# Graph attention layers of a message-passing kernel: sums in batches of three per PSUM bank with one signal each, and the next group's softmax head in five pieces between them

## The chip, the core and the metric

The kernel runs on one core of a Trainium2 chip. The metric is the device time of one execution in microseconds. Engine names: PE is TensorE, DVE is VectorE, ACT is ScalarE, POOL is GpSimd, SP is SyncE, which here only issues DMAs.

## What is computed

Four graph operations follow each other, each with a residual, on 6250 nodes and 206250 edges sorted by destination. The change touches the third, three graph attention layers with four heads of 32 channels. Cut to what matters:

```python
def _gat_layer(x, src, dst, W_i, a_src_i, a_dst_i, b_i):
    n = x.shape[0]
    h = (x @ W_i).reshape(n, H, C)
    es = jnp.einsum('nhc,hc->nh', h, a_src_i)
    ed = jnp.einsum('nhc,hc->nh', h, a_dst_i)
    e = es[src] + ed[dst]
    e = jnp.where(e > 0, e, NEG_SLOPE * e)
    m = jax.ops.segment_max(e, dst, num_segments=n)
    p = jnp.exp(e - m[dst])
    denom = jax.ops.segment_sum(p, dst, num_segments=n)
    alpha = p / denom[dst]
    msg = alpha[:, :, None] * h[src]
    out = jax.ops.segment_sum(msg, dst, num_segments=n)
    return out.reshape(n, H * C) + b_i
...
for i in range(L):
    x = jax.nn.elu(_gat_layer(x, src, dst, W[i], att_src[i], att_dst[i], bias[i]))
```

The fourth operation needs per-node sums and maxima of 48 edge attributes. The kernel computes these running scans ("edge scans") inside the first two attention layers, beside their other work.

## The kernel before

Edges are cut into slots of 128 that touch one tile of 128 nodes each. A group is 32 slots (`GROUP`), a layer has 52 groups (`NG`), in a loop of 26 pairs (`PAIRS`); the two groups of a pair use the two halves `b` of the buffer `gathered`. Each engine runs its own program in order; semaphores tie them. For one group:

- **POOL** issues 32 indirect DMAs (L612), one for each slot: 128 rows of `row_table` (132 weighted features and 4 source scores) into `gathered`. The 32 stand in four quarters of 8 (`ROUND`); before each quarter POOL waits on `att.summed` until the sums of the same quarter two groups earlier, which read the same buffer, are done.
- **DVE, the head**: it adds destination scores (L1704) and, once the whole group has landed, source scores (L1708, L1711); then segment maxima: two scans of 32x512 (L1717, L1719), the carries between slots (L1723 to L1729), two more scans (L1745, L1747), the shift by the maximum (L1752). **PE** transposes between these steps (L1092, L1097, L1099, L1103, L1109) and spreads a scale (L1116); **ACT** takes the exponentials.
- **The sums**: for each slot k DVE weighs 128x132 rows with the probabilities (L1772), PE multiplies them with a 0/1 matrix `pick` (L1124, a sum, recorded as two matmuls), and DVE adds the result into the node tile in `acc` (L1442), four slots behind the weighing (`LEAD`). The sums go round four PSUM banks, one slot in each, with one signal for every slot. An add waits until the add before it has completed, since both may hit one tile.
- In between: the edge scans (L1454, L1456, two pairs for a group, after k = 6 and 26) with their transposes on PE, the building of `pick_t` (L1688) from destination rows, a DMA of 1 MB that SP issues (L480), and its products for the next group's destination scores on PE (L1059), four slots after every fourth sum. ACT builds the `pick` matrices for the next group by quarters.

So the head of a group stands in one piece ahead of its sums, and PE is held for the head's steps in that time:

```python
for k in range(GROUP + LEAD):
    if k < GROUP:
        ...
    if k >= LEAD:
        add_sum(slot, 2 * GROUP + n * NS + slot, FREE_BANKS + n * NS + slot, k - LEAD)
```

After each layer a stage normalises the sums and makes the next `row_table`; POOL's first gather of the next layer waits for it.

## Time and profile before

| what | value |
|---|---|
| time, median of 3 runs | 9807.83 us (9803.92 to 9807.9) |
| profiled execution | 9812.77 us |
| its span, first to last instruction | 9811.0 us |
| busy: PE, DVE, ACT, POOL | 61%, 65%, 36%, 55% of the span |
| mean granted PE clock | 0.702 of full speed |
| groups in three layers | 156, 4992 gathers, 4992 sums |

Busy shares are means over stages with different limits. What an engine's time is worth in a stage is seen from which wait ends last there.

### The profile page before, as it was taken

To read this page: it belongs to the slowest core of one execution; us is meant where nothing else is said; L and a number is where in the kernel's file an instruction comes from. 1 tells how busy PE (TensorE), PEld (TensorE's weight loads), DVE (VectorE), ACT (ScalarE), POOL (GpSimd) and SP (SyncE) were. 2 spreads that over 40 slices of the span, in tenths; PEclk is the share of its full clock that TensorE was granted. 3 is DMA by queue.
4 is the path that set the end of the run, shared out by engine and by line. 5 is a ranking of instruction groups with operands and counts; after the bars stand their busy time and mean duration, and the time that the engine had idled before them with its cause. 6 is when DMAs were issued, how large, how long until landed. Compare 5 with 4: busy or idle time off the path is not lost.

```text
span 9811.0 us, 171249 instructions
## 1 busy us (share of the span) xinstructions
PE 5963.1 (61%) x35242; PEld 4579.8 (47%) x35243; DVE 6419.3 (65%) x22148; ACT 3532.6 (36%) x7849; POOL 5408.7 (55%) x5179
## 2 busy tenths in 40 slices
PE   4999987999555555555545555555544444444446
PEld 3666664666444444444434444444433333433334
DVE  7999983111377777777757777777755666666666
ACT  3555540000244344334434333433433333333334
POOL 1000000001477777777657777777767777777771
PEclk9999998999655565656655555565655666666668
DMA  3333333553144444444334444444432333233331
GB/s 99 131 128 127 131 138 118 190 190 138 55 118 114 116 118 118 113 118 120 101 84 118 114 116 118 117 114 118 119 74 80 82 82 82 78 82 82 82 82 41
DMA packets 608149, 1065.83 MB, mean 109 GB/s; under 512 B 331714, under 2 KB 455651, under 8 KB 561715
## 3 DMA queue, kind: packets, MB, share of 16 engines
q1 hardware_dynamic: 224884, 624.56, 17.9%
q0 software_dynamic: 163136, 355.34, 15.9%
q10 hardware_dynamic: 219648, 81.82, 3.2%
q14 instruction: 460, 3.77, 0.1%
q8 instruction: 21, 0.34, 0.0%
HBM read 798.39 MB, written 262.88 MB: 108 GB/s over the span
## 4 chain that ended last, share of the span: by engine, by line
POOL 31%; DVE 24%; PE 22%; issue 15%; DMA 4%; DVEq 3%; ACT 1%; POOLq 0%; ACTq 0%; SPq 0%
POOL arena L612 31%; PE bank L908 8%; PE bank L1124 6%; DVE arena L1415 6%; DVE arena L1413 5%; DMA arena<-row_table,staged_idx 3%; DVEq L1174 2%; DVE x_mem L1456 1%; DVE arena L1719 1%; DVE arena L1747 1%; DVE arena L1745 1%; DVE arena L1717 1%; DVE acc L1442 1%; PE bank L1071 1%; PE bank L1092 1%
## 5 line engine op out<-in xcount | busy, mean ns | idle before, releaser
L612 POOL DMA_INDIRECT arena<-row_table,staged_idx x4992 | 5137.3, 1029 | 1626.7 <-issue 1588.6
L1124 PE MATMUL bank<-arena 128*128 128x136 f32 x9984 | 2463.6, 396 | 590.7 <-DVE acc L1442 370.1
L1124 PEld LDWEIGHTS bank<-arena 128*128 128x128 f32 x9984 | 1984.7, 271 | 806.6 <-issue 562.9
L767 ACT ACTIVATE pick_dist<-col,dst_local 128x128 bf16<-128x128 f32 x5088 | 1555.1, 388 | 1813.7 <-PE bank L1124 1732.4
L1442 DVE TENSOR_TENSOR acc<-acc,bank 128x136 f32 x4992 | 1473.6, 295 | 674.0 <-PE bank L1124 399.5
L908 PE MATMUL bank<-arena 128*128 128x385 bf16 (+1 forms) x9898 | 1760.5, 327 | 49.5 <-DVE arena L1558 33.0
L1772 DVE TENSOR_TENSOR arena<-arena 128x132 f32<-128x132 f32 x4992 | 1394.7, 290 | 2.5
L560 POOL TENSOR_TENSOR arena<-acc,node_stat 128x896 f32 x14 | 24.6, 1757 | 2289.8 <-POOLq L572 1326.8
L908 PEld LDWEIGHTS bank<-arena 128*128 128x128 bf16 x9898 | 958.4, 98 | 608.4 <-DVE arena L1558 33.3
L1092 PE MATMUL bank<-ident,arena 128*32 128x128 f32 x624 | 160.6, 412 | 1298.7 <-DVE arena L1711 1298.7
L708 ACT CAST arena<-bank 128x784 bf16<-128x784 f32 x800 | 663.4, 830 | 615.1 <-PE bank L933 610.8
L1415 DVE TENSOR_SCALAR arena<-keys_bf,arena 128x196 bf16<-128x196 bf16 x3200 | 878.7, 275 | 0.0
L1413 DVE TENSOR_SCALAR arena<-keys_bf,arena 128x128 bf16<-128x128 bf16 x3200 | 825.9, 258 | 15.6 <-issue 15.6
L770 ACT ACTIVATE arena<-pick_dist,ones 128x1024 f32<-128x1024 bf16 x636 | 730.3, 1148 | 46.7
L1092 PEld LDWEIGHTS bank<-ident,arena 128*32 128x32 f32 x624 | 66.6, 129 | 1332.3 <-DVE arena L1711 1312.8
L793 ACT ACTIVATE arena<-arena 128x128 f32<-128x128 f32 x156 | 48.3, 310 | 1587.9 <-DVE arena L1752 1587.9
L1059 PEld LDWEIGHTS bank<-dst_parts,arena 128*128 128x128 bf16 x5088 | 471.7, 109 | 313.6 <-issue 212.0
L1059 PE MATMUL bank<-dst_parts,arena 128*128 x5088 | 544.0, 182 | 114.0 <-DVE arena L1688 44.8
L1109 PE MATMUL bank<-ident,arena 32*128 32x32 f32 x624 | 94.0, 287 | 691.9 <-DVE arena L1747 691.9
L1708 DVE TENSOR_TENSOR arena<-arena 128x128 f32<-128x128 f32 x156 | 61.2, 392 | 660.4 <-DMA arena<-row_table,staged_idx 656.8
L933 PE MATMUL bank<-arena 128*128 128x196 bf16 x3200 | 408.4, 249 | 63.1 <-DVE arena L1415 60.0
L1109 PEld LDWEIGHTS bank<-ident,arena 32*128 32x128 f32 x624 | 77.6, 209 | 701.0 <-issue 701.0
(347 smaller groups left out, 6093.1 us busy)
## 6 DMA issues: line engine op xcount, KB each, us to landing
arena<-dst_rows SPq DMA_DIRECT2D x159, 1024.0 KB
cell_rows<-arena SPq DMA_DIRECT2D x100, 1568.0 KB, 5.2
arena<-cell_rows SPq DMA_DIRECT2D x100, 1568.0 KB, 6.5
arena<-row_table,staged_idx POOLq DMA_INDIRECT x4992
edge_stats<-x_mem ACTq DMA_DIRECT2D x416, 192.0 KB, 3.1
x_mem<-in_edge_attr SPq DMA_DIRECT2D x208, 192.0 KB
x_mem<-segment_flags SPq DMA_DIRECT2D x416, 96.0 KB
arena<-change_rows SPq DMA_DIRECT2D x312, 64.0 KB
```

Of the source, the lines that this page charges most:

```text
L612: pool.indirect_dma_start(gathered[:, at, :], None, table, bass.IndirectOffsetOnAxis(staged_idx[:, at:at + 1], 0)).then_inc(att_gathered[n ...
L708: nc.scalar.copy(out_cells[:, u * UNIT:(u + 1) * UNIT, :, :], pair[:, :, 0:CELLS].rearrange("p s (j d) -> p s j d", d=SUB)).then_inc(d0.ke ...
L767: nc.scalar.activation(pick_dist[:, k, :], col_index[:, :], ACT.Abs, scale=-1.0, bias=dst_local[:, bass.ds(slot + k, 1)])
L770: nc.scalar.activation(pick[:, where:where + ROUND, :], pick_dist[:, :, :], ACT.Relu, scale=-1.0, bias=ones[:, 0:1]).then_inc(att.picked, 1)
L908: mm = pe.matmul(bank[:, 4 + b, 0:width], cell_mem[f][:, j * P:(j + 1) * P], Hp[:, j, 0:width], start=j == 0, stop=j == NT - 1)
L933: mm = pe.matmul(bank[:, at_bank, at_col:at_col + CELLS], hot_src[:, r, :], hot_cell[:, r, :], start=True, stop=True)
L1059: mm = pe.matmul(bank[:, 2, k * PARTS * HEADS:(k + 1) * PARTS * HEADS], pick_t[:, k, :], dst_parts[:, bass.ds(at[k % 4], PARTS * HEADS)], ...
L1124: pe.matmul(bank[:, 4 + k % 4, 0:ROW], pick[:, k, :], gathered[:, b * GROUP + k, :], start=True, stop=True).then_inc(att.summed, 1)
L1413: dve.tensor_scalar(hot_src[:, s % RING, :], keys_bf[:, 0:P], now[:, f % 2, 1, s:s + 1], None, ALU.is_equal)
L1415: hot = dve.tensor_scalar(hot_cell[:, s % RING, :], keys_bf[:, :], now[:, f % 2, 0, s:s + 1], None, ALU.is_equal)
L1442: dve.tensor_tensor(row, row, bank[:, 4 + k % 4, 0:ROW], ALU.add).then_inc(att.added, 1)
L1772: dve.tensor_tensor(part_rows, part_rows, prob[:, :, k].unsqueeze(2).to_broadcast([P, HEADS, HW]), ALU.mult).then_inc(att.weighted, 1)
```

## The change

1. Sums are made in twelve batches for a group, eight of three slots and four of two (`BATCH_ENDS`), each batch side by side in one bank, over three banks (`SUM_BANKS`). One signal for a batch replaces one for each slot, in both directions between DVE and PE; the adds of a batch follow each other, two batches behind the weighing.
2. The head of group g+1 is cut into five pieces (`score_edges`, `first_scans`, `carries`, `last_scans`, `shift_scores`) which DVE runs between the batches of group g. PE's transposes for them stand between its batches, in bank 7. The last pair of a layer stands outside the loop.
3. POOL's waits on `att.summed` count batches. A quarter waits for the batch that holds its last slot: batches 2, 5, 7 and 11 (`LAST_BATCH`).
4. SP loads destination rows, flags and masks a group further ahead; PE makes the destination scores of group g+2 in two halves (`score_half`); ACT waits for the quarters of a group in the same way, and takes the next head's exponentials ahead of the last quarter's picks.

```diff
-LEAD = 4
+LEAD = 2
+BATCH_ENDS = (0, 3, 6, 9, 12, 15, 18, 21, 24, 26, 28, 30, 32)
+SUM_BANKS = 3
...
+    STEPS = GROUP + 1
+    NBATCH = len(BATCH_ENDS) - 1
+    FREE_REGIONS = 4 + FREE
+    LAST_BATCH = [max(m for m in range(NBATCH) if BATCH_ENDS[m] < (q + 1) * ROUND) for q in range(GROUP // ROUND)]
...
+        BACK_AT, ENDS_AT, CROSS_AT, SCALE_AT = 0, 128, 192, 256
+
+        def region(m, k):
+            at = k - BATCH_ENDS[m]
+            return bank[:, 4 + m % SUM_BANKS, at * ROW:(at + 1) * ROW]
+
...
                 load_dst(0)
-                with sp.Fori(0, PAIRS) as it:
+                for b in range(2):
+                    load_flags(b * GROUP, b)
+                if n < STATS_LAYERS:
+                    for q in range(2):
+                        scan_loads(n, 0, q)
+                sp.wait_ge(att.dst_scored, n * NG + 1)
+                load_dst(GROUP)
...
+                with sp.Fori(0, PAIRS - 1) as it:
...
+                        sp.wait_ge(att.dst_scored, n * NG + it * 2 + b + 2)
+                        load_dst(slot + 2 * GROUP)
+                        sp.wait_ge(att.used, n * NG + it * 2 + b + 1)
+                        load_flags(slot + 2 * GROUP, b)
                         if n < STATS_LAYERS:
                             for q in range(2):
...
-                            pool.wait_ge(att.summed, n * NS + it * (2 * GROUP) + b * GROUP + (q + 1) * ROUND)
+                            pool.wait_ge(att.summed, (n * NG + it * 2 + b) * NBATCH + LAST_BATCH[q] + 1)
...
+                def act_group(it, b, head, ahead):
+                    g = it * 2 + b
+                    if ahead:
+                        stage(1 - b, it + b, it * (2 * GROUP) + (b + 1) * GROUP)
+                    for q in range(RNG):
+                        if n < STATS_LAYERS and q == 2:
+                            scan_out(n, g, 0)
+                        if q == RNG - 1:
+                            if head:
+                                act_exps(n * NG + g + 1)
+                            if n < STATS_LAYERS:
+                                scan_out(n, g, 1)
+                        if head:
+                            act.wait_ge(att.summed, (n * NG + g + 2) * NBATCH + LAST_BATCH[q] + 1)
+                            act_picks(q * ROUND, it * (2 * GROUP) + (b + 1) * GROUP + q * ROUND)
...
+                def turn_ends(head):
+                    pe.wait_ge(att.firsts, head + 1)
...
+                def sum_batch(G, b, m):
+                    ks = range(BATCH_ENDS[m], BATCH_ENDS[m + 1])
+                    if m == 0 or ks[0] % ROUND == 0 or ks[0] // ROUND != ks[-1] // ROUND:
+                        pe.wait_ge(att.picked, G * RNG + ks[-1] // ROUND + 1)
+                    pe.wait_ge(att.weighted, G * NBATCH + m + 1)
+                    freed = 1 + BATCH_ENDS[m + 1 - SUM_BANKS] if m >= SUM_BANKS else BATCH_ENDS[m + 1 - SUM_BANKS - 1] - GROUP
+                    pe.wait_ge(att.added, G * STEPS + FREE_REGIONS + freed)
+                    for k in ks:
+                        mm = pe.matmul(region(m, k), pick[:, k, :], gathered[:, b * GROUP + k, :],
+                                       start=True, stop=True)
+                    mm.then_inc(att.summed, 1)
+
+                def pe_group(it, b, head, ahead):
+                    g = it * 2 + b
+                    G = n * NG + g
+                    slot = it * (2 * GROUP) + (b + 2) * GROUP
+                    for m in range(3):
+                        sum_batch(G, b, m)
+                    if head:
+                        turn_scores(G + 1)
+                    for m in range(3, 5):
+                        sum_batch(G, b, m)
+                    if head:
+                        turn_ends(G + 1)
+                    for m in range(5, 7):
+                        sum_batch(G, b, m)
+                    if n < STATS_LAYERS:
+                        scan_turn(n, g, 0)
+                    if head:
+                        turn_crossings(G + 1)
+                    for m in range(7, 9):
+                        sum_batch(G, b, m)
+                    if ahead:
+                        score_half(0, slot, (G + 2) * 2)
+                    sum_batch(G, b, 9)
+                    if head:
+                        turn_maxima(G + 1)
+                    sum_batch(G, b, 10)
+                    if n < STATS_LAYERS:
+                        scan_turn(n, g, 1)
+                    sum_batch(G, b, 11)
+                    if head:
+                        spread_scale(G + 1)
+                    if ahead:
+                        score_half(1, slot, (G + 2) * 2)
+
+                for part_no in range(2):
+                    score_half(part_no, 0, n * NG * 2)
...
-                        for k in range(GROUP):
-                            first = n * NS + it * (2 * GROUP) + b * GROUP
-                            if k % ROUND == 0:
-                                pe.wait_ge(att.picked, picks + k // ROUND + 1)
-                            pe.wait_ge(att.weighted, first + k + 1)
-                            pe.wait_ge(att.added, first + k + 1)
-                            pe.matmul(bank[:, 4 + k % 4, 0:ROW], pick[:, k, :], gathered[:, b * GROUP + k, :],
-                                      start=True, stop=True).then_inc(att.summed, 1)
-                            if n < STATS_LAYERS and k in TURN_AT:
-                                scan_turn(n, it * 2 + b, TURN_AT.index(k))
-                            if k == 3:
-                                pe.wait_ge(att.turned, n * 2 * (NG + 1) + it * 4 + 2 * (b + 2))
-                            if k % 4 == 3:
-
-                                score_quarter(k // 4, it * (2 * GROUP) + (b + 1) * GROUP)
+                        pe_group(it, b, True, True)
+                pe_group(PAIRS - 1, 0, True, False)
+                pe_group(PAIRS - 1, 1, False, False)
                 if n < LAYERS - 1:
                     table_rows(n3.elu, n * NTG + FREE, n + 1, n + 1)
...
+                def weigh(b, m):
+                    for k in range(BATCH_ENDS[m], BATCH_ENDS[m + 1]):
+                        part_rows = group_rows(b)[:, k, 0:AW].rearrange("p (h c) -> p h c", h=HEADS)
+                        done = dve.tensor_tensor(part_rows, part_rows,
+                                                 prob[:, :, k].unsqueeze(2).to_broadcast([P, HEADS, HW]), ALU.mult)
+                    done.then_inc(att.weighted, 1)
+
+                def add(G, slot, m):
+                    first, last = BATCH_ENDS[m], BATCH_ENDS[m + 1]
+                    _, at = nc.values_load_multi_w_load_instructions(
+                        offsets[0:1, bass.ds(slot + first, last - first)], engines=[DVE_E], min_val=0,
+                        max_val=(NT - 1) * ROW, skip_runtime_bounds_check_because=BOUNDED)
+                    dve.wait_ge(att.summed, (G + 2) * NBATCH + m + 1)
+                    dve.sem_inc(dve_tick, 1)
+                    for k in range(first, last):
+                        row = acc[:, bass.ds(at[k - first], ROW)]
+                        dve.wait_ge(att.added, FREE_REGIONS + G * STEPS + k + 1)
+                        dve.tensor_tensor(row, row, region(m, k), ALU.add).then_inc(att.added, 1)
+
...
+                def dve_group(it, b, head, ahead):
...
+                    def sums(first, last):
+                        for m in range(first, last):
+                            weigh(b, m)
+                            if m >= LEAD:
+                                add(G, slot, m - LEAD)
+
+                    rescale(G, slot)
+                    sums(0, 4)
+                    if head:
+                        score_edges(G + 1, 1 - b, use)
+                    sums(4, 6)
+                    if n < STATS_LAYERS:
+                        scan_edges(n, g, 0)
+                    if head:
+                        first_scans(G + 1, 1 - b, use)
+                    sums(6, 8)
+                    if head:
+                        carries(G + 1, 1 - b)
+                    sums(8, 9)
+                    if ahead:
+                        dve.wait_ge(att.rows_loaded, 16 * (n * NG + 3 + b) + it * 32)
+                        build_pick_t(0)
+                    sums(9, 10)
+                    if head:
+                        last_scans(G + 1, 1 - b)
+                    sums(10, 12)
+                    if n < STATS_LAYERS:
+                        scan_edges(n, g, 1)
+                    if ahead:
+                        build_pick_t(1)
+                    add(G, slot, NBATCH - 2)
+                    if head:
+                        shift_scores(G + 1, 1 - b, slot + GROUP)
+                    add(G, slot, NBATCH - 1)
+
+                dve.wait_ge(att.rows_loaded, 16 * (n * NG + 1))
                 for part_no in range(2):
                     build_pick_t(part_no)
                 if n == STATS_LAYERS:
                     join_streams()
-                with dve.Fori(0, PAIRS) as it:
+                score_edges(n * NG, 0, 0)
...
-                        for k in range(GROUP + LEAD):
-                            if k < GROUP:
-                                part_rows = rows[:, k, 0:AW].rearrange("p (h c) -> p h c", h=HEADS)
-                                dve.tensor_tensor(part_rows, part_rows,
-                                                  prob[:, :, k].unsqueeze(2).to_broadcast([P, HEADS, HW]),
-                                                  ALU.mult).then_inc(att.weighted, 1)
-                            if n < STATS_LAYERS and k in SCAN_AT:
-                                scan_edges(n, it * 2 + b, SCAN_AT.index(k))
-                            if k == LEAD:
-                                dve.wait_ge(att.used, done + 1 + FREE)
-                                dve.sem_inc(dve_tick, 1)
-                            if k >= LEAD:
-                                add_sum(slot, 2 * GROUP + n * NS + slot, FREE_BANKS + n * NS + slot, k - LEAD)
```

PE, loop of the first layer. Before: the head's transposes stand together, then the sums follow one by one. `att_scored`, `att_firsts`, `att_crossed` and `att_maxima` are the head's signals from DVE.

```order
L1092 MATMUL bank<-ident,arena 32x128 [waits att_scored]
L1092 MATMUL bank<-ident,arena 32x128 x3
L1097 MATMUL bank<-ident,arena 4x32 [waits att_firsts]
L1099 MATMUL bank<-ident,arena 4x32
L1103 MATMUL bank<-ident,cross 32x4 [waits att_crossed]
L1104 MATMUL bank<-ident,cross 32x4
L1109 MATMUL bank<-ident,arena 128x32 [waits att_maxima]
L1109 MATMUL bank<-ident,arena 128x32 x3
L1114 ISA
L1116 MATMUL bank<-log_scale,arena 128x4 [waits att_log_scale,att_picked]
L1122 ISA [waits att_picked]
L1124 MATMUL bank<-arena 128x136 [waits att_added,att_weighted]
```

After, the same engine inside a group: batch 4 of group g, then the two transposes that need the first scans of group g+1, then batch 5 and batch 6 of group g.

```order
L1161 REGISTER_ALU
L1163 REGISTER_ALU [waits att_weighted]
L1165 MATMUL bank<-arena 128x136 [waits att_added]
L1165 MATMUL bank<-arena 128x136 x2
L1126 MATMUL bank<-ident,arena 4x32 [waits att_firsts]
L1128 MATMUL bank<-ident,arena 4x32
L1160 REGISTER_ALU
L1161 REGISTER_ALU [waits att_picked]
L1163 REGISTER_ALU [waits att_weighted]
L1165 MATMUL bank<-arena 128x136 [waits att_added]
L1165 MATMUL bank<-arena 128x136 x2
```

The transposes that wait on `att_firsts` have moved from ahead of the group's sums to between batches 4 and 5 of the group before.

DVE, first layer, after: the end of `scan_edges` and the first scans of group g+1's head, then batch 6 of group g (three weighs and the start of its adds). The landing of group g+1 is awaited two batches ahead of this place, at L1769 (`att0_gathered1`).

```order
L1853 TENSOR_TENSOR acc<-acc,bank 128x136
L1518 ISA
L1519 ISA [waits stats_loaded0]
L1522 SCALAR_TENSOR_TENSOR x_mem<-x_mem 96x512 [waits stats_turned,stats_scanned]
L1524 SCALAR_TENSOR_TENSOR x_mem<-x_mem 96x512
L1777 ISA
L1779 SCALAR_TENSOR_TENSOR arena<-arena,bank 32x512 [waits att_score_rows,att_flags1]
L1781 SCALAR_TENSOR_TENSOR arena<-arena 32x512
L1839 TENSOR_TENSOR arena<-arena 128x132 x3
```

Before, the same scans stood directly behind the landing and the scores, with nothing of the sums between:

```order
L1708 TENSOR_TENSOR arena<-arena 128x128 [waits att0_gathered0]
L1711 SCALAR_TENSOR_TENSOR arena<-arena 128x128
L1715 ISA
L1717 SCALAR_TENSOR_TENSOR arena<-arena,bank 32x512 [waits att_score_rows,att_flags0]
L1719 SCALAR_TENSOR_TENSOR arena<-arena 32x512
L1723 SCALAR_TENSOR_TENSOR carry_f<-masks,carry_f,bank 4x32 [waits att_ends]
L1725 SCALAR_TENSOR_TENSOR carry_b<-masks,bank 4x32
L1728 TENSOR_TENSOR cross<-carry_f,masks 4x32
L1729 TENSOR_TENSOR cross<-carry_b,masks 4x32
L1731 ISA
```

The head scans have moved behind batches 4 and 5 and one pair of edge scans of the group before.

## Rows read from the trace of the kernel before

**Rows 1.** The page: chain that ended last; costliest groups, busy, mean ns | idle.

```profile
POOL 31%; DVE 24%; PE 22%; issue 15%; DMA 4%; DVEq 3%; ACT 1%; POOLq 0%; ACTq 0%; SPq 0%
...
L612 POOL DMA_INDIRECT arena<-row_table,staged_idx x4992 | 5137.3, 1029 | 1626.7 <-issue 1588.6
```

**Rows 2.** Windows of the first and third layer: busy us (x instructions), clock, DMA.

```profile
2635.00:4862.00 2227.00, 1182.89 (x6458) 1002.52 (x6458) 1571.02 (x4600) 896.21 (x2237) 1719.70 (x1664) 0.60 0.45 118
...
7410.00:9608.00 2198.00, 1022.55 (x5642) 827.78 (x5642) 1362.16 (x4428) 779.05 (x2015) 1690.56 (x1664) 0.63 0.31 82
```

**Rows 3.** Waits of POOL: us in total, times, longest.

```profile
POOL arena L612 <- issue: 1588.6, 4867, 53.1
...
POOL arena L612 <- PE bank L1124: 38.1, 125, 0.3
```

**Rows 4.** One line's instructions, L612: min/median/max ns, first and last start.

```profile
L612 POOL DMA_INDIRECT arena<-row_table,staged_idx x4992: 940/944/1957, 2635.1 to 9607.0; - x200
```

**Rows 5.** Timeline, first layer, landing and head of a group: start, us [idle before].

```profile
4046.50 0.37 SPq L480 DMA_DIRECT2D arena<-dst_rows  x1
...
4048.05 0.94 POOL L612 DMA_INDIRECT arena<-row_table,staged_idx  x1 [0.30 <-issue]
...
4052.89 0.39 DVE L1708 TENSOR_TENSOR arena<-arena 128x128 f32<-128x128 f32 x1 [2.16 <-DMA arena<-row_table,staged_idx]
...
4053.36 0.29 DVE L1711 SCALAR_TENSOR_TENSOR arena<-arena 128x128 f32<-128x128 f32 x1
...
4054.85 1.21 DVE L1717 TENSOR_TENSOR_SCAN arena<-arena,bank 32x512 f32<-32x512 f32 x1 [1.20 <-PE bank L1092]
...
4056.13 1.21 DVE L1719 TENSOR_TENSOR_SCAN arena<-arena 32x512 f32<-32x512 f32 x1
...
4057.52 0.23 PE L1099 MATMUL bank<-ident,arena 32*4 32x32 f32 x1
...
4060.90 1.95 POOL L612 DMA_INDIRECT arena<-row_table,staged_idx  x1 [0.30 <-issue]
4061.94 1.21 DVE L1747 TENSOR_TENSOR_SCAN arena<-arena 32x512 f32<-32x512 f32 x1
...
4065.62 1.11 DVE L1772 TENSOR_TENSOR arena<-arena 128x132 f32<-128x132 f32 x5
```

**Rows 6.** Timeline, first layer, sums of the group of rows 5.

```profile
4067.85 1.27 DVE L1454 TENSOR_TENSOR_SCAN x_mem<-x_mem 96x512 f32<-96x512 bf16 x1
...
4070.22 0.27 DVE L1442 TENSOR_TENSOR acc<-acc,bank 128x136 f32 x1
...
4070.92 0.29 DVE L1772 TENSOR_TENSOR arena<-arena 128x132 f32<-128x132 f32 x1
...
4071.49 0.29 DVE L1442 TENSOR_TENSOR acc<-acc,bank 128x136 f32 x1 [0.28 <-issue]
...
4072.68 0.94 POOL L612 DMA_INDIRECT arena<-row_table,staged_idx  x1 [0.30 <-issue]
...
4076.53 1.62 PE L1124 MATMUL bank<-arena 128*128 128x136 f32 x6
...
4089.28 0.30 DVE L1442 TENSOR_TENSOR acc<-acc,bank 128x136 f32 x1 [0.22 <-DVE acc L1442]
...
4090.94 0.30 DVE L1442 TENSOR_TENSOR acc<-acc,bank 128x136 f32 x1 [0.84 <-PE bank L1124]
```

**Rows 7.** Timeline, third layer, landing of a group.

```profile
8711.08 0.36 SPq L480 DMA_DIRECT2D arena<-dst_rows  x1
...
8718.95 0.94 POOL L612 DMA_INDIRECT arena<-row_table,staged_idx  x1 [0.30 <-issue]
...
8721.63 0.39 DVE L1708 TENSOR_TENSOR arena<-arena 128x128 f32<-128x128 f32 x1 [3.56 <-DMA arena<-row_table,staged_idx]
```

**Rows 8.** Timeline of DVE, end of the first layer: last landing, last add.

```profile
4867.93 0.39 DVE L1708 TENSOR_TENSOR arena<-arena 128x128 f32<-128x128 f32 x1 [5.82 <-DMA arena<-row_table,staged_idx]
...
4905.67 0.30 DVE L1442 TENSOR_TENSOR acc<-acc,bank 128x136 f32 x1 [0.56 <-PE bank L1124]
```

312 lines of the change are left out of this document (161 added, 151 removed).

## The prediction

> **What bounds the kernel now.** I read the page first, then the attention layers as windows, the waits, one line's instructions, and last the timeline of single groups.
>
> The page's chain of waits credits DVE with 24% and PE with 22% [rows 1]. That reads as if the softmax head and the sums stood on the path. It also gives POOL 31% and issue 15%, and POOL's gather group has 5137.3 us busy and 1588.6 us of idle time called issue [rows 1]. Those two together fill the layers: the first layer's window is 2227 us for 1664 gathers, that is 1.338 us a gather or 42.8 us a group of 32; the third layer's is 2198 us, 1.321 us or 42.3 us a group [rows 2].
>
> Is POOL ever held up? The wait list says no: 125 gathers had PE named as releaser, 38.1 us together, the longest 0.3 us, which is the same 0.30 us that stands before every gather [rows 3]. So no gather waited for a sum. Chain steps through DVE and PE are ties in which the following goes by PE's last event. POOL, not DVE or PE, sets the pace. Its shortest gather is 0.940, its median 0.944, its mean 1.029 us [rows 1, 4].
>
> How much slack is there? In the first layer's group of [rows 5] the last gather ends at 4048.99, its data lets DVE go at 4052.89 (3.90 us later), the weighing starts at 4065.62 and the group's last add ends at 4091.24 [rows 5, 6]. POOL needs the first eight of these sums only when it starts the group after next, a full 42.8 us after 4048.99: they are early by some 20 us. DVE has about 4 us to spare per group with the edge scans, more without. Nothing of this is on the path in the steady state, so taking waits out of DVE or PE there gives back nothing.
>
> **The change, part by part.**
>
> *Distance between reader and writer.* A group's landing is now awaited in the middle of the group before it: DVE waits for gather g+1 after four batches of g, and PE's batch 5 of g stands behind the transposes that need DVE's first two head scans of g+1 (the order lists show both). Gather g+2, second quarter, waits for batch 5 of g, since that batch holds rows 15 to 17. So between the end of gather g+1 and the second quarter of gather g+2 there are now only eight gathers: 0.30 + 8 x 1.338 = 11.0 us. Before there were 32 and more.
>
> *What must fit into 11.0 us*, counted from the landing t0, in the two layers with edge scans:
> - scores: L1708 start to L1711 start 0.47, to the next instruction 0.21: 0.68 [rows 5]
> - two batches of weighing and adding. Weighs start every 0.21 us (five in 1.11 with the last one's 0.29) [rows 5]. The first add after a weigh with a register load starts 0.57 later (4070.92 to 4071.49), each further add 0.52 after the one before, since it waits for its completion (0.30 and 0.22 idle), and the next weigh 0.21 after that [rows 6]. A batch of three: 0.42 + 0.57 + 1.04 + 0.21 = 2.24; two: 4.48
> - edge scans: 4067.85 to 4070.22, 2.37 [rows 6]
> - first head scans: 4054.85 to 4057.34, 2.49 [rows 5]
> - PE's two small transposes: 4057.34 to 4057.75, 0.41 [rows 5]
> - batch 5, three sums: six matmul records in 1.62 [rows 6]
> - signal to POOL: 0.1, an estimate from the 0.18 between L1719's end and PE's L1099 [rows 5].
>
> Sum 12.15 us after t0. (Batch 3, behind the transposes of the scores, holds nobody up: L1717 starts 1.96 after the landing, three sums more make 3.6, and its first add comes at 3.9.) From the end of the gather's issue to t0 the first layer shows 3.90 us, the third 1.74 [rows 5, 7]. The difference goes with the 1 MB load of destination rows: SP issues it 2.5 us before the end of issue in the first (4046.50 against 4048.99), 8.8 us before it in the third (8711.08 against 8719.89). After the change this load follows PE's second score half, which ends some 35 us after t0, about 9 us before the next end of issue, as in the third layer. I take 1.7 us; the other end is 3.9.
>
> So batch 5 is there 1.7 + 12.15 = 13.85 us after the end of issue, 2.85 us late. In the third layer, without the 2.37 us: 11.5 against 0.30 + 8 x 1.321 = 10.9, 0.6 us late. Groups 2 to 51 of each layer meet it: 100 x 2.85 + 50 x 0.6 = 315 us. The later quarters have more room: batch 11, which the fourth quarter needs, ends at about t0 + 32 (10.0 to the end of the first head scans as above, 11.7 for the batches up to its weighs, some 5.3 of the head's 8.3 us between 4057.34 and 4065.62 [rows 5], 2.4 for the second edge scans, an estimated 2.5 for their transposes and two sums on PE), while POOL, already delayed, comes there at 13.85 + 16 x 1.338 - 1.7, t0 + 33.6. That margin is thin but does not depend on the landing.
>
> A page speaks to the landing term. The Trainium skill, "DMA: Bandwidth & Descriptors", section "Issuing engines are not separate DMA queues", says that transfers from all engines interleave on the same 16 DMA engines; [rows 5, 7] agree. Its section "Anatomy of one DMA — SWDGE (gpsimd) path" gives a fixed cost of some 2.0 us; with that in place of 1.7 the sum would, as an estimate, be 45 us higher.
>
> *Sums in batches.* 12 signals instead of 32 save PE and DVE waits that nobody waited for. The adds now stand in a row without weighs between them: a group's sums take 32 x 0.21 + 12 x 0.57 + 20 x 0.52 = 24.0 us, where they took 25.6 - 2 x 2.37 = 20.9 [rows 5, 6]. DVE's group was 12.7 + 25.6 = 38.3 us with scans; with 3.1 more and some 2 us of head waits filled it becomes 39.4, under 45.6 (42.8 + 2.85) and so hidden; if the cover went, each microsecond more would cost 156 us. In the path above the cost is counted (two batches).
>
> *Bank 7 for the head, flags a group earlier, picks by quarter.* PE's transposes no longer share banks with the sums; cost and gain nothing, POOL's gathers hide both sides. ACT's work is unchanged: 896.21 us in the first layer's 52 groups, 17 of 42.8 us each [rows 2]. Flags are loaded a group ahead: 0.
>
> *End of a layer.* Before: landing of the last gather 4867.93, last add ends 4905.97, 38.0 us [rows 8]. Now, at that landing, group 50 still has 20 weighs and 26 adds (ten batches) open: 20 x 0.21 + 10 x 0.57 + 16 x 0.52 = 18.2, with its two edge scans 22.9. Group 51's sums are longer by 24.0 - 20.9 = 3.1. Of the head's waits for PE (1.20 us is the first [rows 5]) some 2 us are filled. 22.9 + 3.1 - 2 = 24.0 us in each scan layer, 19.3 in the third: 67 us. Nothing hides it, since the next stage waits for the last add. The start of a layer stays: group 0 lands at the same time, and groups 0 and 1 need no release.
>
> *Sum:* 315 + 67 = 382 us. The profiled execution took 9812.77 us (span 9811.0), so it would be 10195; the median of the three runs, 9807.83, is 5 us lower: 10190. A measurement of this kernel tells about 0.2%, 20 us.
>
> **The rivals.**
> 1. *The landing stays late* (16%). Speaking for it: the loads of flags and edge attributes and the stores of edge statistics move too, and any of them may come to lie at the end of issue. Against: a load at -8.8 us was harmless in the third layer. 100 x 2.2 more: 10410.
> 2. *The eleven microseconds suffice* (6%). That needs t0 to batch 5 in 9.3 us, not 12.15, with the scans 2.8 us shorter than any row shows. Only the ends remain: 9808 + 67 = 9875, still slower.
> 3. *Faster* (5%). POOL's gathers are not all 0.944 long: beside the head scan L1747 one took 1.95 [rows 5], and mean less median is 0.085 us, 4992 x 0.085 = 424 us in all. Should the scans now fall into time in which POOL waits, or no longer meet a gather, up to that comes back: with no late release besides it would be 9808 + 67 - 424 = 9450. It decides only if the release costs less than 2.3 us a group ((424 - 67) / 156) and the stretch goes wholly. Against: at most the first scan pair lies near the wait, L1747 lies over the third quarter's gathers, and a scan's length is unchanged. The Trainium skill, "SBUF — State Buffer", section "Who interferes with whom", says that a DVE instruction with two SBUF inputs contends with GpSimd's reads. By the rule taken alone the weighs would stretch gathers too, but the gather at 4072.68, amid weighs, takes 0.94 [rows 6], so the trace agrees only for the scans.
> 4. *Batches cost more than counted* (11%): a register load and its waits before three adds instead of among weighs. Half a microsecond more per batch is 1.0 on the path, 150 us: 10340. Beyond 0.5 DVE's 39.4 + 12 x 0.5 reaches POOL's group and bounds it: at 0.8 it is 49.0, 3.4 us over 45.6 in 100 groups: 10530.
>
> My forecast has 62%. The range 10090 to 10410 goes down by 1 us a group on the late release of the scan layers, and up to rival 1 and the near end of rival 4; rivals 2 and 3 and the far end of 4 stay out, and some of the forecast's own tail, about 2 in 10. Slower 0.94, of it nearly all by more than 1%; same 0.02; faster 0.04.
>
> **What would show it.** In the profile after, POOL's gather gets a wait for PE's sums, at the second quarter only: some 2.5 to 3 us in the scan layers, 0.6 in the third. The first layer's window grows to about 2370 us, the third's to 2230. DVE's wait before the score add ends with the gather's landing 1.7 to 2 us after the last issue. Batch 5's first matmul starts right after the transposes of seg_f and seg_m. From the last landing of a layer to the last add some 62 us. The forecast is wrong if POOL's waits stay at 0.3 us, if they stand at the fourth quarter, or if the mean gather drops well under 1.02 us.

## The result, and the profile after

| | before | after |
|---|---|---|
| time, median of 8 runs | 9807.87 us (9802.24 to 9814.21) | 10180.62 us (10176.54 to 10187.5) |
| profiled execution, span | 9812.77, 9811.0 us | 10165.66, 10163.9 us |

The ratio is 1.0381, 95% interval 1.037 to 1.0392: the change makes the kernel 3.8% slower. The forecast was 10190 us.

The page of the kernel after, its chain and the gather's group, which answers to [rows 1]:

```profile
DVE 29%; POOL 21%; issue 17%; PE 17%; DVEq 10%; DMA 4%; ACT 1%; POOLq 0%; SPq 0%; ACTq 0%
...
L630 POOL DMA_INDIRECT arena<-row_table,staged_idx x4992 | 4921.1, 986 | 2161.7 <-issue 1522.2
```

The chain again names DVE first, and again that is not where the time is. The gathers' line says more: idle time rose by 535 us (1626.7 to 2161.7), and busy time fell by 216 us (5137.3 to 4921.1).

POOL's waits at that line, in the windows of the three layers one after the other (2627 to 5012, 5167 to 7544, 7733 to 9950 us): total, times, longest.

```profile
POOL arena L630 <- PE bank L1165: 259.5, 117, 4.7
```

```profile
POOL arena L630 <- PE bank L1165: 256.3, 137, 4.7
```

```profile
POOL arena L630 <- PE bank L1165: 123.7, 95, 2.3
```

Where [rows 3] had 38.1 us in 125 times of at most 0.3, there are now 639.5 us in 349 times. The 0.30 us that stands before every gather is in each of them; without it 535 us are left: 224, 215 and 95 us by layer, or 4.5, 4.3 and 1.9 us in each of 50 groups. All of it stands at the second quarter except 14 us in the first layer, which stand at the first quarter of every second group (more on that under e5).

The windows of the first and third layer, which answer to [rows 2]; the columns are the same:

```profile
2627.00:5012.00 2385.00, 1215.90 (x6396) 1050.95 (x6396) 1541.66 (x4550) 853.50 (x2189) 1652.24 (x1664) 0.60 0.43 109
...
7733.00:9950.00 2217.00, 1142.71 (x5596) 977.05 (x5596) 1320.18 (x4382) 768.36 (x1990) 1614.16 (x1664) 0.56 0.30 80
```

158 us more in the first layer, 19 in the third. PE's granted clock had no part in the first layer's loss, since it is 0.60 in both windows; in the third it fell from 0.63 to 0.56. A timeline of one group of the first layer, from the landing to the gather that waited (start, us, [idle before]):

```profile
4045.06 0.39 DVE L1769 TENSOR_TENSOR arena<-arena 128x128 f32<-128x128 f32 x1 [5.26 <-DMA arena<-row_table,staged_idx]
...
4050.35 1.28 DVE L1522 TENSOR_TENSOR_SCAN x_mem<-x_mem 96x512 f32<-96x512 bf16 x1
...
4052.69 0.94 POOL L630 DMA_INDIRECT arena<-row_table,staged_idx  x1 [0.30 <-issue]
4052.73 1.18 DVE L1779 TENSOR_TENSOR_SCAN arena<-arena,bank 32x512 f32<-32x512 f32 x1
...
4053.99 1.21 DVE L1781 TENSOR_TENSOR_SCAN arena<-arena 32x512 f32<-32x512 f32 x1
...
4055.38 0.23 PE L1128 MATMUL bank<-ident,arena 32*4 32x32 f32 x1
...
4055.67 3.05 PE L1165 MATMUL bank<-arena 128*128 128x136 f32 x12
...
4057.53 2.45 ACT L785 ACTIVATE pick_dist<-col,dst_local 128x128 bf16<-128x128 f32 x8 [8.63 <-PE bank L1165]
...
4058.22 0.94 POOL L630 DMA_INDIRECT arena<-row_table,staged_idx  x1 [4.59 <-PE bank L1165]
```

The chain of the prediction can be read off it. From the landing to the first head scan are 7.67 us (its working gives 7.53), the two scans take 2.47, PE's transposes end at 4055.61, 10.55 after the landing (10.43). PE's row holds batches 5 and 6 together. ACT waits for the same value as POOL and starts at 12.47. POOL starts at 13.16, 0.69 us after ACT. By the times of the signals in the same trace, batch 5 signals 1.79 us after the transposes, ACT starts 0.12 us after that signal and POOL 0.82 us after it, the same in all 150 groups that wait there.

### The profile page after: what moved, and what is told of

Its sections match the earlier page's. It is cut to its first block, busy times and chain, and to the rows that moved or that the text cites. A ratio compares the mean times of both kernels' runs of the same rounds, so it can differ in the third digit from the quotient of the medians.

```text
span 10163.9 us, 163827 instructions
## 1 busy us (share of the span) xinstructions
PE 6188.6 (61%) x35146; PEld 4863.0 (48%) x35147; DVE 6347.4 (62%) x22142; ACT 3451.6 (34%) x7713; POOL 5192.5 (51%) x5179
## 4 chain that ended last, share of the span: by engine, by line
DVE 29%; POOL 21%; issue 17%; PE 17%; DVEq 10%; DMA 4%; ACT 1%; POOLq 0%; SPq 0%; ACTq 0%
POOL arena L630 21%; PE bank L941 8%; DVE acc L1853 6%; DVE arena L1499 5%; DVE arena L1497 5%; DVEq L1258 4%; PE bank L1165 4%; DMA arena<-row_table,staged_idx 4%; DVE arena L1839 4%; DVEq L1845 3%; DVEq L1853 1%; PE bank L1104 1%; DVE arena L1779 1%; DVE x_mem L1524 1%; PE bank L1241 1%
## 5 line engine op out<-in xcount | busy, mean ns | idle before, releaser
L630 POOL DMA_INDIRECT arena<-row_table,staged_idx x4992 | 4921.1, 986 | 2161.7 <-issue 1522.2
L1165 PE MATMUL bank<-arena 128*128 128x136 f32 x9984 | 2431.4, 423 | 256.7 <-DVE arena L1839 232.7
L1165 PEld LDWEIGHTS bank<-arena 128*128 128x128 f32 x9984 | 2179.6, 314 | 345.1 <-DVE acc L1832 219.0
L785 ACT ACTIVATE pick_dist<-col,dst_local 128x128 bf16<-128x128 f32 x4992 | 1525.9, 388 | 1560.9 <-PE bank L1165 1287.7
L1839 DVE TENSOR_TENSOR arena<-arena 128x132 f32<-128x132 f32 x4992 | 1150.5, 287 | 0.0
L1092 PE MATMUL bank<-dst_parts,arena 128*128 x4992 | 652.9, 188 | 661.5 <-issue 433.8
L806 ACT CAST staged_idx<-src_of 128x32 int32 (+1 forms) x153 | 33.3, 218 | 1590.4 <-DMA arena<-row_table,staged_idx 1590.4
L1769 DVE TENSOR_TENSOR arena<-arena 128x128 f32<-128x128 f32 x156 | 60.9, 390 | 806.1 <-DMA arena<-row_table,staged_idx 803.7
L1104 PE MATMUL bank<-ident,x_mem 96*128 96x96 f32 x1664 | 295.9, 354 | 342.1 <-DVE x_mem L1524 342.1
L1126 PE MATMUL bank<-ident,arena 32*4 32x32 f32 x156 | 32.2, 206 | 772.5 <-DVE arena L1781 772.5
L966 PE MATMUL bank<-arena 128*128 128x196 bf16 x3200 | 408.6, 249 | 63.5 <-DVE arena L1499 60.2
```

The lines of the kernel that those rows point to most:

```text
L630: pool.indirect_dma_start(gathered[:, at, :], None, table, bass.IndirectOffsetOnAxis(staged_idx[:, at:at + 1], 0)).then_inc(att_gathered[n ...
L785: nc.scalar.activation(pick_dist[:, k, :], col_index[:, :], ACT.Abs, scale=-1.0, bias=dst_local[:, bass.ds(slot + k, 1)])
L966: mm = pe.matmul(bank[:, at_bank, at_col:at_col + CELLS], hot_src[:, r, :], hot_cell[:, r, :], start=True, stop=True)
L1092: mm = pe.matmul(bank[:, 2, k * PARTS * HEADS:(k + 1) * PARTS * HEADS], pick_t[:, k, :], dst_parts[:, bass.ds(at[k % 4], PARTS * HEADS)], ...
L1165: mm = pe.matmul(region(m, k), pick[:, k, :], gathered[:, b * GROUP + k, :], start=True, stop=True)
L1839: done = dve.tensor_tensor(part_rows, part_rows, prob[:, :, k].unsqueeze(2).to_broadcast([P, HEADS, HW]), ALU.mult)
```

## Experiments

In the table, all times are of profiled executions, in us. "Release" is POOL's wait for the sums, less 0.30 a time; "gathers" is the busy time of the 4992 gathers; "ends" is the time from the last landing of a layer to its last add, summed over three layers, less the 108.8 of the kernel before. The last columns are the sum of the three against the kernel before (gathers less 5137.3), and the span less 9811.0.

| kernel | median | release | gathers | ends | sum | span |
|---|---|---|---|---|---|---|
| before | 9808 | 0 | 5137.3 | 0 | 0 | 0 |
| after | 10181 | 535 | 4921.1 | +59 | +378 | +353 |
| e1_ends_late | 9932 | 213 | 4990.7 | +61 | +127 | +127 |
| e2_ends_turns_late | 9846 | 112 | 5005.3 | +54 | +34 | +34 |
| e3_head_later | 9828 | 3 | 5121.1 | +39 | +26 | +4 |
| e4_dst_late | 10302 | 609 | 4947.0 | +59 | +478 | +459 |
| e5_single_sums | 10188 | 481 | 5007.7 | +42 | +393 | +372 |
| e7_scan_twice | 9799 | 1 | 5120.0 | +4 | -13 | -19 |
| e8_head_whole | 10105 | 368 | 5029.9 | +7 | +268 | +296 |
| e9_order_by_layer | 9756 | 4 | 5050.2 | +44 | -39 | -52 |
| e10_lone_scan | 9887 | 1 | 5212.6 | 0 | +76 | +71 |
| e11_edge_scans_behind | 10094 | 143 | 5239.1 | +60 | +305 | +290 |
| e12_order_swapped | 9928 | 1 | 5232.4 | +45 | +141 | +120 |
| e13_singles_head_later | 9762 | 1 | 5088.0 | +14 | -34 | -52 |

Three terms give the time of all thirteen changed kernels within 30 us. The remainder is in the last landings, up to 4 us a layer sooner after the last issue (in e8 later, since DVE comes to them late), and in the first gather's start, which lay between 2627 and 2639 us whatever the kernel.

**e1_ends_late.** On PE, in the changed kernel:

```diff
                     for m in range(3, 5):
                         sum_batch(G, b, m)
-                    if head:
-                        turn_ends(G + 1)
                     for m in range(5, 7):
                         sum_batch(G, b, m)
+                    if head:
+                        turn_ends(G + 1)
```

> The changed kernel with one thing moved on PE: the transposes of the next group's seg_f and seg_m (turn_ends) stand behind batches 5 and 6 of the sums instead of ahead of them, so batch 5 no longer needs anything of the next group's landing. Theory (the late release is the wait at the second quarter): in the changed kernel the gather at L630 waited 639.5 us for PE's bank L1165; that goes. The next link is batch 11, which ended some 31 us after the landing, while POOL, no longer delayed, gets to its fourth quarter at about the same time: small waits of up to 1 us there. Of the +353 us the release made 535 and the shorter gathers gave back 216; if both go back, 9808 + 50 for the layer ends + up to 100 for the fourth quarter + part of the stretch: 9860 to 9990, about 9940. Rival (DVE's batches or the landing bound the group, and the wait for PE is only where it shows): stays within 60 us of 10180.

Measured: 9932.43 us, ratio 1.0123 (1.0106 to 1.014). The second quarter's gap is 0.30 us in all three layers. POOL's waits for sums in the whole run are now:

```profile
POOL arena L630 <- PE bank L1165: 296.3, 277, 4.1
```

What is left of the release stands at the fourth quarter (1.6 and 2.2 us a group, with the 0.30) and, in the first layer, at the first quarter (1.4). The theory holds: one place in PE's order is worth 248 us.

**e2_ends_turns_late.** As e1, and on PE:

```diff
                     sum_batch(G, b, 10)
-                    if n < STATS_LAYERS:
-                        scan_turn(n, g, 1)
                     sum_batch(G, b, 11)
                     if head:
                         spread_scale(G + 1)
+                    if n < STATS_LAYERS:
+                        scan_turn(n, g, 1)
```

> As the run before, and also the second turn of the edge scans and spread_scale stand behind batch 11 on PE, so that batch 11 needs neither. Theory: the small wait at the fourth quarter goes too, POOL waits for no sum anywhere, and what is left over the kernel before is the end of the layers, some 50 us: about 9860, with the gathers' mean back at 1.02 us or more. Rival (the release was never the price, it is the order of DVE's work): no different from the run before, and both near 10180.

Measured: 9846.36 us, ratio 1.0037 (1.0024 to 1.005). The fourth quarter's wait is gone; a wait at the first quarter stays in the scan layers (112 us), which the text did not expect, and the gathers' mean is 1.003 us, not 1.02. The total is near the expected 9860 because these two offset each other. All but 4 us of that wait stand in every second group, the one that follows DVE's stall at the top of its loop (see e5).

**e3_head_later.** The head later on DVE and likewise on PE: its first two pieces two batches later, the carries, the first build of pick_t and the last scans one batch, the shift where it was:

```diff
-                    sums(0, 4)
+                    sums(0, 6)
                     if head:
                         score_edges(G + 1, 1 - b, use)
-                    sums(4, 6)
+                    sums(6, 8)
...
-                    sums(6, 8)
+                    sums(8, 9)
                     if head:
                         carries(G + 1, 1 - b)
...
-                    sums(9, 10)
+                    sums(10, 11)
                     if head:
                         last_scans(G + 1, 1 - b)
...
```

> The changed kernel with all five pieces of the next group's head two batches later, on DVE and on PE: the landing is awaited after batch 5 (six batches), and batches 0 to 5 need nothing of it. Theory: the release of the second quarter (batch 5) is again ahead of the landing, so POOL's wait there goes, as in the first run; the landing finds six batches open instead of eight, so the end of each layer is shorter by about two batches, 4.5 us, against the changed kernel. Batches 8 and 11 come at the same time as before after the landing or a little earlier. Expected 9830 to 9900. Rival (head pieces moved later make DVE the bound, or the fourth quarter's batch 11 late by some us): 10000 or more, with a wait at the fourth quarter.

Measured: 9828.05 us, ratio 1.002 (1.001 to 1.0029). The release is 3 us, the ends are 20 us shorter than after the change. As the theory has it, and 2 us below its range.

**e4_dst_late.** On SP, in the changed kernel:

```diff
                         sp.wait_ge(att.dst_scored, n * NG + it * 2 + b + 2)
+                        sp.wait_ge(att.summed, (n * NG + it * 2 + b + 2) * NBATCH + 3)
                         load_dst(slot + 2 * GROUP)
```

> The changed kernel with one wait more on SP: the 1 MB load of destination rows also waits for the third batch of sums of the group before, so that it falls near the last gather's end of issue again, as in the kernel before. It prices the landing term by itself (the first rival of the prediction). Theory: the landing goes from 1.7 to 2.0 us back to 3.5 to 4 us after the last issue, every following release is later by the same 1.5 to 2.2 us, and the time rises by 150 groups x 1.5 to 2.2 us: 230 to 330 us, to 10400 to 10500. Rival (the landing's place does not matter, since the wait is for something else on DVE or PE): within 60 us of 10180.

Measured: 10301.6 us, ratio 1.051 (1.0488 to 1.0531); its four runs spread over 59 us, and the profiled one is 30 us under the median. The sign is right, the size (121 us over the changed kernel) about half of the least that was expected. The load was typically issued 5.0 and 5.1 us ahead of the end of issue in the scan layers, against 1.3 in the kernel before, and the landing moved from 2.0 and 1.7 to 2.7 and 2.6 us behind it, not to 4. In the third layer the load came 6.3 us ahead and the landing hardly moved (1.73 to 1.84). With the landing 0.7 and 0.9 us later, the second quarter's gap grew by 0.8 and 0.9. The landing counts one for one, and here the prediction's 1.7 was right.

**e5_single_sums.** Batches undone, pieces kept (three banks, one sum in each; DVE, PE and the waits follow, the adds stand three sums behind the weighing, and DVE loads the places of four sums at a time):

```diff
-BATCH_ENDS = (0, 3, 6, 9, 12, 15, 18, 21, 24, 26, 28, 30, 32)
+PIECE = (0, 3, 6, 9, 12, 15, 18, 21, 24, 26, 28, 30, 32)
+BATCH_ENDS = tuple(range(33))
...
-            at = k - BATCH_ENDS[m]
+            at = 0
...
```

> The changed kernel with the batches undone and the head in pieces kept: every sum is its own batch, in one of three PSUM banks, with a signal of its own; the head's pieces stand at the same rows. The second quarter then needs row 15 alone, not rows 15 to 17. Theory (the late release is a chain of single costs, of which batching is one): six rows ahead of row 15 on DVE at 0.65 us instead of 0.75 (20.9 and 24.0 us by 32), and PE's one sum instead of three (about 1.1 us less), so some 1.7 us less wait at the second quarter in each of 150 groups, 255 us, of which the gathers' stretch takes back up to a third; layer ends 3 us shorter each: about 10000, 9950 to 10080. Rival (only the head's place counts, not the batch's size): 10150 to 10200.

Measured: 10188.01 us, ratio 1.0388 (1.0372 to 1.0404): no faster than the changed kernel. The expectation fell, yet not as the rival had it. The second quarter's gap did shrink by 0.9 to 1.0 us, not 1.7. Against that the gathers took 87 us more, and in the first layer a mean gap of 2.2 us came up at the first quarter, where DVE no longer kept pace. Two things delay it in the window from 2700 to 4900 us: it waits 409 us for PE's single sums (174 in the changed kernel), and it stalls at the first instruction of its loop, once in a turn of two groups:

```profile
DVE acc L1836 <- issue: 211.2, 23, 10.6
```

That is 9.2 us a turn; the changed kernel has 147.7 us in 23 times there, 6.4 a turn. The gap follows the stall: beyond the usual 0.30 us it sums to 97 us in the groups at the top of the loop and to 0.1 in the others. The waits at the first quarter after the change (14 us), in e1 (52) and e11 (51) stand in the same groups. So this run does not price the batches alone.

**e8_head_whole.** Pieces undone, batches kept. PE also makes the destination scores of a group inside the sums of the group before, no longer two groups ahead:

```diff
...
                     add(G, slot, NBATCH - 2)
+                    add(G, slot, NBATCH - 1)
                     if head:
+                        score_edges(G + 1, 1 - b, use)
+                        first_scans(G + 1, 1 - b, use)
+                        carries(G + 1, 1 - b)
+                        last_scans(G + 1, 1 - b)
                         shift_scores(G + 1, 1 - b, slot + GROUP)
-                    add(G, slot, NBATCH - 1)
```

> The changed kernel with the pieces undone and the batches kept: on DVE and PE the next group's head stands in one piece behind all of the group's batches, as in the kernel before; the destination scores go into the sums of the group before. Theory: POOL's releases are some 20 us early again, so no gather waits for a sum; DVE's group is 24.0 + 4.7 + 12.7 = 41.4 us against POOL's 42.8, still hidden; each layer's end is the 38 us of before plus the 3.1 that the batches cost: 9808 + 9, so 9800 to 9840, with some tens of us either way by how scans meet gathers. Rival (batches cost half a microsecond more than counted, the prediction's fourth): DVE's group is 47 us and bounds the scan layers: 10200 or more.

Measured: 10105.39 us, ratio 1.0302 (1.0286 to 1.0318). The expectation missed by 290 us. The rival's consequence came, DVE bounds the scan layers, by a smaller cost per batch. The timeline of DVE, from one group's first head instruction to the next:

```profile
4039.55 0.55 DVE L1756 TENSOR_REDUCE arena<-bank 128x128 f32<-128x384 f32 x1
...
4052.86 0.30 DVE L1823 TENSOR_TENSOR acc<-acc,old_scale 128x132 f32 x1 [1.16 <-ACT old_scale L813]
...
4084.72 0.55 DVE L1756 TENSOR_REDUCE arena<-bank 128x128 f32<-128x384 f32 x1
```

The head is 13.3 us (12.7 assumed) and the rest 31.9. Of these, from start to start, the edge scans are 4.8 and the two builds of pick_t 1.3, which in the kernel before stood in the head's waits for PE and were forgotten; 25.8 are left for twelve batches (24.0 assumed, 20.9 in the kernel before). So 45.2 us, not 41.4, and DVE's stall at the top of its loop comes on top, once in two groups:

```profile
DVE acc L1823 <- issue: 125.7, 23, 5.8
```

That row is of the first layer, 2700 to 4900 us. The kernel before has the same stall at its loop's first instruction (L1704, 84.8 us in 24 times in the first layer), ahead of the wait for the landing, where it costs nothing. From one group to the next DVE takes 46.7 us on average in that layer, over the 42.8 that POOL needs. Batches with the head whole are thus bad for another reason than batches with the head in pieces.

**e11_edge_scans_behind.** On DVE, in the changed kernel:

```diff
-                    if n < STATS_LAYERS:
-                        scan_edges(n, g, 0)
                     if head:
                         first_scans(G + 1, 1 - b, use)
+                    if n < STATS_LAYERS:
+                        scan_edges(n, g, 0)
```

> The changed kernel with the first pair of edge scans on DVE behind the head's first two scans instead of ahead of them. It tests one term of the prediction's sum, the 2.37 us of edge scans on the path from the landing to batch 5. Theory: in the two scan layers POOL's wait at the second quarter falls by those 2.4 us, from 4.2 to 1.9; the third layer stays. 100 x 2.37 = 237 us less, of which the gathers' stretch takes back up to 100: 9950 to 10050, about 9990. Rival (batch 5 waits for something else, or DVE's order there does not count): 10140 or more.

Measured: 10093.85 us, ratio 1.0288 (1.0272 to 1.0304), between theory and rival. ACT, which waits for the same batch as POOL, starts 9.9 us after the landing in both scan layers, where the changed kernel has 12.5: the 2.37 us were on the path. In the third layer, which has no edge scans, it stays at 9.8 against 9.9. The second quarter's gap is 0.30 in both scan layers; more of it went than the 2.37, since POOL itself comes later: its gathers took 318 us more. The next run shows why.

**e12_order_swapped.** The same exchange in the scan layers of e9_order_by_layer (below), where nothing waits for a release.

> The kernel of e9_order_by_layer with the same exchange in its two scan layers: the head's first scans ahead of the edge scans. No release waits there, so by the theory only the meeting of scans and gathers can change: four scans still run in one train, so 9756 within 20 us. Rival (the head 2.4 us earlier shortens DVE's group or the landing's lateness): 9700 to 9735.

Measured: 9928.45 us, ratio 1.0121 (1.0105 to 1.0136), 173 us above e9, which neither the theory nor the rival expected. Timeline, second layer:

```profile
6344.36 1.20 DVE L1803 TENSOR_TENSOR_SCAN arena<-arena,bank 32x512 f32<-32x512 f32 x1
6345.30 0.94 POOL L630 DMA_INDIRECT arena<-row_table,staged_idx  x1 [0.30 <-issue]
6345.64 1.21 DVE L1805 TENSOR_TENSOR_SCAN arena<-arena 32x512 f32<-32x512 f32 x1
6346.55 3.66 POOL L630 DMA_INDIRECT arena<-row_table,staged_idx  x1 [0.30 <-issue]
6346.78 1.25 DVE L1546 TENSOR_TENSOR_SCAN x_mem<-x_mem 96x512 f32<-96x512 bf16 x1
6347.95 1.25 DVE L1548 TENSOR_TENSOR_SCAN x_mem<-x_mem 96x512 f32<-96x512 bf16 x1
```

A gather that starts 0.30 us before the end of L1805 ends 1.0 us after L1548 (49.20): it was held through three scans. L1546 and L1548 each start 0.07 to 0.08 us before the scan ahead has ended. Gathers above 2.1 us are 103 in this run and in e11, 3 in the changed kernel; the 100 more cost some 260 us.

**e7_scan_twice.** In the kernel before:

```diff
                         dve.tensor_tensor_scan(seg_m[:, ::-1], end_flag[:, b, ::-1], seg_f[:, ::-1], FAR,
+                                               ALU.add, ALU.max)
+                        then()
+                        dve.tensor_tensor_scan(seg_m[:, ::-1], end_flag[:, b, ::-1], seg_f[:, ::-1], FAR,
                                                ALU.add, ALU.max).then_inc(att.maxima, 1)
```

> The kernel before with the head's last scan (L1747) run a second time on the same data, which changes no result. It adds 1.2 us of DVE work in each of 156 groups, inside DVE's slack, so POOL waits for nothing new. Theory of the stretch (a gather that starts while a DVE scan is under way ends later by the rest of that scan): one more gather in each group is held up by some 0.3 to 1.0 us, 50 to 150 us together, and the layers' ends grow by 1.2 us each: about 9900. Rival (the long gathers come from traffic of the DMA engines, or the scan only happens to lie beside them): 9808 + 4, no measurable change.

Measured: 9798.61 us, ratio 0.9995 (0.9986 to 1.0004). By its number the rival won. The trace shows why the number says nothing against the mechanism. Timeline, third layer:

```profile
8744.86 1.21 DVE L1717 TENSOR_TENSOR_SCAN arena<-arena,bank 32x512 f32<-32x512 f32 x1 [1.20 <-PE bank L1092]
8745.16 0.94 POOL L612 DMA_INDIRECT arena<-row_table,staged_idx  x1 [0.30 <-issue]
...
8746.14 1.21 DVE L1719 TENSOR_TENSOR_SCAN arena<-arena 32x512 f32<-32x512 f32 x1
8746.41 1.71 POOL L612 DMA_INDIRECT arena<-row_table,staged_idx  x1 [0.30 <-issue]
...
8750.65 1.21 DVE L1745 TENSOR_TENSOR_SCAN arena<-arena 32x512 f32<-32x512 f32 x1
8750.92 1.71 POOL L612 DMA_INDIRECT arena<-row_table,staged_idx  x1 [0.30 <-issue]
8751.94 1.21 DVE L1747 TENSOR_TENSOR_SCAN arena<-arena 32x512 f32<-32x512 f32 x1
8752.93 1.20 POOL L612 DMA_INDIRECT arena<-row_table,staged_idx  x1 [0.30 <-issue]
8753.22 1.21 DVE L1750 TENSOR_TENSOR_SCAN arena<-arena 32x512 f32<-32x512 f32 x1
```

The gather at 50.92 is held by L1745. The next comes out in step with the train (a free gather with its gap takes 1.24, scans stand 1.29 apart), meets only the last 0.22 us of L1747 and takes 1.20. The added scan L1750 holds nobody.

**e10_lone_scan.** Also in the kernel before, the same scan, but alone amid the sums:

```diff
+                            if k == 16:
+                                dve.tensor_tensor_scan(seg_m[:, ::-1], end_flag[:, b, ::-1], seg_f[:, ::-1], FAR,
+                                                       ALU.add, ALU.max)
```

> The kernel before with one scan more, on its own amid the sums (after the weighing of row 16), on data that are already used up, so that no result changes. In e7_scan_twice a third scan behind two others cost nothing, since after the first hold POOL's 1.24 us a gather keeps step with scans 1.29 us apart. Theory (a gather that starts under a scan ends later by the rest of that scan): a lone scan of 1.21 us nearly always meets a gather's start, at a phase that repeats from group to group, so 0 to 1.2 us a group, 0.6 as a mean: 156 x 0.6 = 94, about 9900 and anywhere between 9820 and 9990; gathers that start under it take 0.94 us plus its rest. Rival (no such hold): 9808, and the gathers beside the new scan take 0.94 to 1.0.

Measured: 9887.16 us, ratio 1.0082 (1.0068 to 1.0096), as the theory has it (9900). Timeline, third layer:

```profile
8704.19 1.20 DVE L1776 TENSOR_TENSOR_SCAN arena<-arena 32x512 f32<-32x512 f32 x1
8704.37 1.79 POOL L612 DMA_INDIRECT arena<-row_table,staged_idx  x1 [0.30 <-issue]
8706.47 0.95 POOL L612 DMA_INDIRECT arena<-row_table,staged_idx  x1 [0.30 <-issue]
```

Over the run 153 gathers start under the new scan. Together they take 88 us more than 0.944 us each would, and the excess follows what is left of the scan at their start (correlation 1.00). DVE had time to spare, POOL had not: work that is hidden on DVE costs time on POOL. The stretch of gathers is shown.

**e9_order_by_layer.** The scan layers in the order of e3, the third layer in the order of e1:

```diff
...
+                    if n < STATS_LAYERS:
+                        sums(0, 6)
+                        if head:
+                            score_edges(G + 1, 1 - b, use)
...
+                    else:
+                        sums(0, 4)
+                        if head:
+                            score_edges(G + 1, 1 - b, use)
...
```

> Two orders in one kernel: in the two layers with edge scans the pieces stand two batches later (as in e3_head_later), in the third layer they stand as in the changed kernel with the transposes of the ends behind batches 5 and 6 on PE (as in e1_ends_late, whose third layer took 2174 us against 2245 in e3_head_later and 2238 in the kernel before, with no wait of POOL and a mean gather of 0.971 us). Theory (the stretch depends on when scans start relative to gathers, and the layers are independent): 9828 - 69 = about 9760, faster than the kernel before by 0.5%. Rival (the short gathers of that layer were chance of the run or belong to the other layers' order): 9815 to 9830.

Measured: 9755.68 us, ratio 0.9947 (0.9933 to 0.9961), faster than both kernels and 4 us off the expectation. The third layer's window:

```profile
7411.00:9538.00 2127.00, 1125.65 (x5596) 963.46 (x5596) 1318.11 (x4382) 767.94 (x1989) 1619.52 (x1664) 0.57 0.32 84
```

POOL is busy there for 1619.52 us, where [rows 2] has 1690.56 for the same 1664 gathers: the 71 us are all in their length.

**e13_singles_head_later.** e3 with single sums, as in e5.

> The kernel of e3_head_later (head two batches later, no release late) with every sum a batch of its own in one of three banks, as in e5_single_sums. It prices the batches where no release waits. Theory (batching costs DVE 3.1 us a group, hidden, and only the layers' ends show it): 9828 - 9, so 9805 to 9835. Rival (with three banks and single sums DVE waits for PE at nearly every add, 409 us in 2200 of the first layer in e5_single_sums against 174 in the changed kernel, and becomes the bound of the first layer or of both): 9900 to 10050.

Measured: 9761.59 us, ratio 0.995 (0.9937 to 0.9964), 66 us under e3 and better than either text. The ends give 25 us of it, the gathers 33. Here DVE keeps pace in the first layer too. So a batch of three is not free even where nothing waits for it: with batches an end of layer is 7 to 10 us longer, not the 3.1 of the prediction. The two kernels also differ in how far the adds stand behind the weighing and in how DVE loads the sums' places, as e5 does, and which of these the 7 to 10 us belong to was not tested.

A kernel with the order of e9 and the single sums of e13 was not tried. It may be faster than both, but e12 shows that the gathers' term can't be added up ahead of a run.

## Why the forecast came out, term by term

The total was 9 us off. Its terms were not: two errors of opposite sign cancelled.

| term | predicted | profile |
|---|---|---|
| late release, two scan layers | 285 | 440 |
| late release, third layer | 30 | 95 |
| stretch of the gathers | 0 | -216 |
| ends of layers: landing to last add, last issue to landing | 67, 0 | 59, -10 |
| first start, and between layers | 0 | -15 |
| sum | 382 | 353 |

- **The place of the wait** was right: second quarter (but for 14 us), release by batch 5, behind PE's transposes. e1 removes it by moving one call on PE.
- **"Signal to POOL: 0.1, an estimate"** is the step that was mis-sized: 0.82 us measured, in each of the 150 groups. It was taken from PE's pick-up of a DVE signal, and ACT's 0.12 us shows that for another engine such a value would have been right. The path is 13.16 us from the landing, not 12.15; of the 1.0 us more, 0.7 are this term, 0.2 batch 5 (1.79 for 1.62) and 0.1 the way to the transposes. Part of it could have been read in [rows 4, 5]: the 0.30 us ahead of each gather stand there also when POOL waits for nothing, so a late signal is likely followed by at least those.
- **"POOL free at 0.30 + 8 x 1.338 = 11.0"** was too late by 0.1 us in the first layer and by 0.4 in the second, and in the third, where 10.9 was used, by 0.5, because the mean gather, 1.029, was used for the first quarter, while most gathers there take 0.94. In the second layer of the changed kernel this quarter takes 10.6 us. With both corrections 2.85 becomes 2.85 + 1.0 + 0.4 = 4.25, and 4.3 was measured there. In the first it is 2.85 + 1.0 + 0.1, and 0.3 for the landing at 1.96 us, which makes 4.25 against 4.2 at that quarter. In the third layer the path is 10.6 us, not 9.8: 0.6 + 0.8 + 0.5 = 1.9, as measured.
- **"The gathers' own mean length unchanged"** (the case of rival 3) failed: 986 ns, and the prediction had named a mean well under 1.02 as a sign against it. The mechanism was rival 3's, in half its size. Part of it is that POOL now mostly stands idle while L1781 runs (4053.99 in the timeline above): above 0.944 us each, the gathers that start under this scan took 77 us before (as L1719) and take 9 now. The larger part is that the other long instructions fall elsewhere in the gathers' rhythm: L1745, now L1809, 143 and 31 us; the edge scans 88 and 70; the builds of pick_t 86 and 36. It needed no missing release to work; the two are not alternatives. Two readings in rival 3 were wrong. The gather of 1.95 us in [rows 5] starts under L1745, not L1747. And the one at 4072.68 starts under an add, not a weigh; the 723 gathers of the kernel before that do start under a weigh take 0.98 us, so the weighs stretch them too, if little.
- **Landing** 1.7 us after issue: 1.96, 1.72 and 1.73 measured by layer. Rival 1 did not occur, and e4 priced it.
- **Batches** (rival 4): on the path as counted (7.67 against 7.53). Off it they cost more than counted, 25.8 and not 24.0 us in a group of e8, and more at the ends (e13 against e3, with the reserve made there). It stayed mostly hidden in the changed kernel, where DVE still waits for a landing 40 times in the 2200 us of the first layer that were read, 3.8 us on average.
- **Ends**: 60.2 us from the last landing to the last add in the first layer, 62 predicted. The rows of DVE:

```profile
5015.38 0.39 DVE L1769 TENSOR_TENSOR arena<-arena 128x128 f32<-128x128 f32 x1 [7.50 <-DMA arena<-row_table,staged_idx]
...
5074.87 0.72 DVE L1853 TENSOR_TENSOR acc<-acc,bank 128x136 f32 x2 [2.25 <-PE bank L1165]
```

Had the release alone been sized right, the forecast would have been 10410, some 230 us too high. That it came out is luck in the stretch.

## What to carry to other kernels

Count the room between the reader and the writer of a buffer before work is moved in between: 32 gathers became eight, and the place of one pair of transposes in PE's queue decided 248 us. When a queue is the bound, look at the length of its instructions as well as its waits, since another engine's hidden work can stretch them. How much depends on the order of that work: the same scans cost 173 us more in e12 than in e9, and an instruction that starts together with a scan is not held, while one that starts a little later is. So try the order and measure it. A total that fits does not show that its terms do: compare each with the trace.
